# First layer of a four-block vision stack: scaling a pooled unit two steps behind its taps

## The diff under test

On VectorE the scaling of a unit moves from behind the next unit's taps into the taps two steps later (after tap 1), the low half of the same unit after tap 5, and the low relative parts from the next step into their own (from after tap 6 on, the rest behind the last tap). TensorE projects ahead of the transposes, and takes the variance of the unit before behind its taps; ScalarE pads ahead of copying the values and shifts after the square. The maxima of block 0 use four banks in place of two, and stand between the last scalings and low halves; two of them, in place of eight, come ahead of the last variance.

```diff
--- before.py
+++ after.py
@@ -305,8 +305,8 @@
             return sum(t == 2 for t, _ in POOL_UNITS[:u])
 
         REL_STEPS = {4: range(0, 4), 5: range(4, 10), 6: range(10, 16)}
-        LOW_AFTER_TAP = 4
-        FIRST_MAXIMA = 8
+        GAIN_AFTER_TAP, LOW_AFTER_TAP, REL_AFTER_TAP = 1, 5, 6
+        FIRST_MAXIMA = 2
 
         def rel_tiles(step):
 
@@ -323,7 +323,7 @@
 
         def bank_of_maximum(l, b, n):
 
-            return n % 2 if l == 0 and b == 0 else 6 + n % 2
+            return n % 4 if l == 0 and b == 0 else 6 + n % 2
 
         PLAIN_UNITS = {2: [(t, g) for t in (0, 1) for g in range(CH)],
                        3: [(t, g) for g in range(CH) for t in (0, 1)]}
@@ -606,12 +606,25 @@
                             pe.wait_ge(w_lo, w_count(0, POOL_UNITS[u][0]))
                         project(banks[:, c, :], *POOL_UNITS[u], c, lay["qkv_full"])
 
+                def variance(step):
+
+                    pe.wait_ge(lay["squared"], step)
+                    if step >= 2 and POOL_UNITS[step - 2][0] == 2:
+                        pe.wait_ge(lay["vt_read"], values_before(step - 1))
+                    elif step >= 2:
+                        pe.wait_ge(lay["logged"], step - 1)
+                    for c in range(NHALF):
+                        last = mm(banks[:, 2 + c, :], average[:, :], square[:, half(c)], True, True)
+                    last.then_inc(lay["var_full"], 1)
+
                 proj(0)
                 for u in range(units + 2):
 
                     transposed = u >= 2 and POOL_UNITS[u - 2][0] == 2
                     if rel_tiles(u - 1):
                         pe.wait_ge(lay["prep_read"], rel_tiles(u - 1)[-1] + 1)
+                    if u + 1 < units:
+                        proj(u + 1)
                     if transposed:
                         pe.wait_ge(lay["f_ready"], u - 1)
                         pe.wait_ge(lay["logged"], u - 1)
@@ -619,18 +632,8 @@
                             last = nc.tensor.transpose(banks[:, 2 + k // QT, chunk(k % QT)],
                                                        pooled[:, chunk(k)], ident[:, :])
                         last.then_inc(lay["vt_full"], 1)
-                    if u + 1 < units:
-                        proj(u + 1)
-                    if 1 <= u <= units:
-                        pe.wait_ge(lay["squared"], u)
-                        if transposed:
-                            pe.wait_ge(lay["vt_read"], values_before(u - 1))
-                        elif u >= 2:
-                            pe.wait_ge(lay["logged"], u - 1)
-                        for c in range(NHALF):
-                            last = mm(banks[:, 2 + c, :], average[:, :], square[:, half(c)], True, True)
-                        last.then_inc(lay["var_full"], 1)
                     if u == units:
+                        variance(u)
                         first_maxima_pass(range(FIRST_MAXIMA, MAX_TILES))
                     if u >= units:
                         continue
@@ -651,6 +654,8 @@
                                       i == PE_TAPS - PE_TAPS_OF_UNIT[u], False)
                     if PE_TAPS_OF_UNIT[u]:
                         last.then_inc(lay["taps_read"], 1)
+                    if u >= 1:
+                        variance(u)
                     for n in rel_tiles(u):
                         if n == 0:
                             pe.wait_ge(lay["table_lo"], 1)
@@ -675,6 +680,8 @@
             def first_maxima_pass(tiles):
 
                 for n in tiles:
+                    if n == 2:
+                        pe.wait_ge(L[0]["logged"], len(POOL_UNITS))
                     max_tile(0, 0, n)
 
             def group_ready(l, g):
@@ -696,7 +703,10 @@
 
                 lay = L[l]
                 j, tq, h = n // (NHALF * QT), n // NHALF % QT, n % NHALF
-                if MAX_TILES * b + n >= 2:
+                if l == 0 and b == 0:
+                    if n >= 4:
+                        pe.wait_ge(lay["max_read"], n - 3)
+                elif MAX_TILES * b + n >= 2:
                     pe.wait_ge(lay["max_read"], MAX_TILES * b + n - 1)
                 if l == 0 and b and b % NHALF == 0 and n == 0:
                     group_ready(0, b // NHALF)
@@ -1075,23 +1085,24 @@
                 pad(0)
                 weights_high(0, W_ORDER[0][2])
                 for u in range(units + 2):
+                    if u + 1 < units:
+                        pad(u + 1)
                     if u >= 2 and POOL_UNITS[u - 2][0] == 2:
                         act.wait_ge(lay["vt_full"], values_before(u - 1))
                         nc.scalar.activation(values[:, POOL_UNITS[u - 2][1], :, :], banks[:, 2:4, :], ACT.Copy)\
                             .then_inc(lay["vt_read"], 1)
-                    if u + 1 < units:
-                        pad(u + 1)
                     if 1 <= u <= units:
                         deviation(u - 1)
                         for n in rel_tiles(u):
                             relative_high(0, n, rel_bank(n))
-                        shift(u - 1)
                     if u < units:
                         act.wait_ge(lay["centered"], u + 1)
                         if u >= 1:
                             act.wait_ge(lay["var_full"], u)
                         d = 4 + 2 * (u % 2)
                         nc.scalar.activation(square, banks[:, d:d + 2, :], ACT.Square).then_inc(lay["squared"], 1)
+                    if 1 <= u <= units:
+                        shift(u - 1)
                     if 1 <= u <= units and POOL_UNITS[u - 1][0] != 2:
                         high(u - 1)
                     if u == CH - 1:
@@ -1298,7 +1309,7 @@
                                                    gain, rstd.rearrange("p (c n) -> p c n", c=NHALF),
                                                    ALU.mult, ALU.mult).then_inc(lay["scaled"], 1)
 
-                for u in range(units + 2):
+                for u in range(units):
                     if u < units:
                         t, g = POOL_UNITS[u]
                         dve.wait_ge(lay["padded"], NHALF * (u + 1))
@@ -1317,25 +1328,31 @@
                                     link(ins)
                                 else:
                                     ins.then_inc(lay["conved"], 1)
-                            if 1 <= tap <= len(rel_tiles(u - 1)):
-                                r = rel_tiles(u - 1)[tap - 1]
-                                relative_low(0, r, rel_bank(r))
+                            if tap == GAIN_AFTER_TAP and u >= 2:
+                                post(u - 2)
                             if tap == LOW_AFTER_TAP and u >= 2:
                                 low(u - 2)
+                            if REL_AFTER_TAP <= tap < n - 1 and rel_tiles(u):
+                                r = rel_tiles(u)[tap - REL_AFTER_TAP]
+                                relative_low(0, r, rel_bank(r))
+                        for r in rel_tiles(u)[n - 1 - REL_AFTER_TAP:]:
+                            relative_low(0, r, rel_bank(r))
                     if u == 0:
                         weights_low(0, W_ORDER[0][2])
-                    if u == units + 1:
-                        for n in range(FIRST_MAXIMA, FIRST_MAXIMA + GH):
-                            maximum(0, 0, n)
-                    if u >= units:
-                        low(u - 2)
-                    if u == units:
-                        for n in range(FIRST_MAXIMA):
-                            maximum(0, 0, n)
-                    if 1 <= u <= units:
-                        post(u - 1)
                     if u == CH:
                         table(0)
+                post(units - 2)
+                for n in range(2):
+                    maximum(0, 0, n)
+                low(units - 2)
+                for n in range(2, 6):
+                    maximum(0, 0, n)
+                post(units - 1)
+                for n in range(6, 12):
+                    maximum(0, 0, n)
+                low(units - 1)
+                for n in range(12, MAX_TILES):
+                    maximum(0, 0, n)
 
             def maximum(l, b, n):
                 lay = L[l]
@@ -1448,10 +1465,7 @@
                     nc.vector.tensor_tensor(o[:, b, :], o[:, b, :], q[:, b, :], ALU.add).then_inc(lay["o_ready"], 1)
 
                 scaled = o_scaled if l == 0 else lay["o_ready"]
-                if l == 0:
-                    for n in range(FIRST_MAXIMA + GH, MAX_TILES):
-                        maximum(0, 0, n)
-                else:
+                if l:
                     dve.wait_ge(lay["prep_read"], PREP_TILES[l])
                 negated(0)
                 for b in range(BLOCKS - 1):
```

## What the kernel has to compute

```python
x = x + _L0_conv_ref(_gn(x), ...)
x = x + _L1_conv_ref(_gn(x), ...)
x = x + _L2_conv_ref(_gn(x), ..., 12)
x = x + _L3_conv_ref(_gn(x), ...)

def _L0_conv_ref(x, w_qkv, b_qkv, w_pool_q, ...):
    qkv = x @ w_qkv.T + b_qkv
    ...
    q = layer_norm(dwconv3x3(q, w_pool_q), g_q, b_q)
    k = layer_norm(dwconv3x3(k, w_pool_k), g_k, b_k)
    v = layer_norm(dwconv3x3(v, w_pool_v), g_v, b_v)
    ...
    attn = jnp.einsum('bqc,bkc->bqk', qf * scale, kf)
    ...
    rel_h = jnp.einsum('bhwc,hkc->bhwk', r_q, Rh)
    rel_w = jnp.einsum('bhwc,wkc->bhwk', r_q, Rw)
    attn = attn.reshape(B * nh, H, W, H, W) + rel_h[:, :, :, :, None] + rel_w[:, :, :, None, :]
    attn = jax.nn.softmax(attn.reshape(B * nh, H * W, H * W), axis=-1)
    o = attn @ vf
    ...
    return o @ w_proj.T + b_proj
```

## Baseline

| | before |
|---|---|
| time, median of three runs | 1057.23 us (1054.48 to 1059.75) |
| the profiled execution | 1057.37 us, span 1055.6 us |
| PE busy | 935.9 us (89%) |
| DVE (VectorE) busy | 682.7 us (65%) |
| ACT (ScalarE) busy | 441.6 us (42%) |
| mean granted TensorE clock | 0.932 of full speed |

### Profiler output for the unedited kernel

One profiled execution on the slowest core, in us unless ns is written; L12 is line 12 of the kernel. 1 busy time (PEld: TensorE's weight loads), 2 busy tenths in 40 slices (PEclk: granted clock), 3 DMA queues, 4 the chain that ended last, 5 costly groups with the idle time before them and its releaser, 6 DMA issues.

```text
span 1055.6 us, 11967 instructions
## 1 busy us (share of the span) xinstructions
PE 935.9 (89%) x4786; PEld 356.8 (34%) x4786; DVE 682.7 (65%) x994; ACT 441.6 (42%) x493; POOL 486.1 (46%) x192
## 2 busy tenths in 40 slices
PE   3998685899999987997867899999997899999988
PEld 2345431233333224633533333333234332222223
DVE  4997656766666865226447776666636886767653
ACT  2464342155555540122220255555642215665571
POOL 0010002098888960000230289888940408777781
PEclk9999987599999998788988899999997989999999
DMA  6020442210000004000393000000020510000001
GB/s 209 1 70 21 60 68 65 81 41 12 3 10 11 11 11 153 1 0 0 90 139 71 8 1 12 12 3 10 13 78 22 146 35 1 12 9 5 11 18 64
DMA packets 33171, 41.84 MB, mean 40 GB/s; under 512 B 9600, under 2 KB 24272, under 8 KB 33116
## 3 DMA queue, kind: packets, MB, share of 16 engines
q1 hardware_dynamic: 29788, 33.21, 12.7%
q0 software_dynamic: 3328, 7.87, 4.1%
HBM read 14.79 MB, written 1.57 MB: 15 GB/s over the span
## 4 chain that ended last, share of the span: by engine, by line
PE 66%; DVE 21%; ACT 4%; SPq 3%; DMA 3%; issue 3%; DVEq 0%; ACTq 0%
PE banks L565 65%; DVE negmax_half L1343 6%; DVE probs L1315 5%; SPq L367 3%; DVE xn_o L1448 2%; DMA ka<-stage 2%; DVE xn_o L1468 1%; DMA average<-in_average 1%; ACT probs L1151 1%; DVE xn_o L1245 1%; DVE values L1402 1%; DMA qa<-rinv 1%; DVE stats L1485 1%; DVE probs L1313 1%; DVE values L1240 1%
## 5 line engine op out<-in xcount | busy, mean ns | idle before, releaser
L1343 DVE TENSOR_REDUCE negmax_half<-banks 128x1 f32<-128x512 f32 x576 | 374.3, 687 | 164.9 <-PE banks L565 162.6
L525 POOL TENSOR_TENSOR probs<-probs,arena 128x2048 f32<-128x2048 f32 x52 | 236.8, 4555 | 120.8 <-ACT arena L1151 114.4
L565 PE MATMUL banks<-ka,qa 96*128 96x512 f16 x576 | 232.1, 406 | 36.5 <-DVE negmax_half L1343 19.2
L565 PE MATMUL banks<-qa,ka 97*128 97x512 f16 x576 | 212.8, 387 | 2.8 <-ACT probs L1151 2.7
L1151 ACT ACTIVATE arena<-banks 128x1024 f32<-128x1024 f32 x136 | 137.8, 1024 | 95.9 <-PE banks L565 93.8
L565 PE MATMUL banks<-qb,kb 128*128 128x512 f16 x384 | 147.4, 384 | 0.0
L525 POOL TENSOR_TENSOR probs<-probs,stage 128x2048 f32<-128x2048 f32 x26 | 119.0, 4579 | 18.7 <-ACT stage L1151 15.2
L565 PEld LDWEIGHTS banks<-ka,qa 96*128 96x128 f16 x576 | 56.2, 99 | 190.3 <-DVE negmax_half L1343 139.1
L565 PE MATMUL banks<-xn_o,arena 128*128 128x512 f16 x378 | 96.9, 416 | 14.9 <-DVE xn_o L1245 14.1
L565 PEld LDWEIGHTS banks<-qa,ka 97*128 97x128 f16 x576 | 55.2, 99 | 133.7 <-ACT arena L1151 34.4
L1151 ACT ACTIVATE stage<-banks 128x1024 f32<-128x1024 f32 x64 | 65.2, 1025 | 43.1 <-PE banks L565 40.1
(11 more groups left out here) (178 smaller groups left out, 1014.7 us busy)
## 6 DMA issues: line engine op xcount, KB each, us to landing
qa<-rinv SPq DMA_DIRECT2D x15, 256.0 KB
probs<-in_wqkv SPq DMA_DIRECT2D x6, 576.0 KB, 5.6
ka<-stage SPq DMA_DIRECT2D x48, 64.0 KB, 2.2
qa<-in_wqkv SPq DMA_DIRECT2D x3, 576.0 KB, 8.9
wproj<-in_wproj SPq DMA_DIRECT2D x3, 576.0 KB, 3.9
ka<-in_onehot SPq DMA_DIRECT2D x12, 130.0 KB
x<-in_x SPq DMA_DIRECT2D x3, 512.0 KB, 4.3
kb<-in_onehot SPq DMA_DIRECT2D x12, 128.0 KB
```

What stands on the lines that cost most here:

```text
L525: nc.gpsimd.tensor_tensor(prob(l, b, 0), prob(l, b, 0), prob(l, b, t), ALU.add)\
L565: return nc.tensor.matmul(o, lhs, rhs, start=start, stop=stop, skip_group_check=True)
L1343: nc.vector.tensor_reduce(negmax_half[:, n // 2, n % 2:n % 2 + 1], banks[:, bank_of_maximum(l, b, n), :], AX.X, ALU.max, negate=True).then ...
```

## Forecast, written ahead of the run

The prediction took VectorE to set the pace in the first layer's units; 32.6 us of waits saved, less 14 us new waiting and 5 us for TensorE's clock, gave about 13.5 us net: 1043.5 us, between 1036 and 1053.

## Measured

The kernel now needs 1.6% less time.

| | before | changed |
|---|---|---|
| time, median | 1057.87 us (1054.48 to 1059.75) | 1040.19 us (1039.15 to 1041.20) |
| ratio, 95% interval | | 0.9836 (0.9808 to 0.9865) |
| span of the profiled execution | 1055.6 us | 1037.7 us |
| first tap of unit 0 to end of unit 8's taps | 30.62 to 161.55: 130.9 us | 29.77 to 148.94: 119.2 us |
| from there to the end of block 0's maxima | to 196.29: 34.7 us | to 177.16: 28.2 us |

The times are medians of four executions; the ratios are those of the means. At the end of unit 8's taps the same work lies behind VectorE in both kernels (the scalings and low halves of units 0 to 6, all relative parts), so the two stretches can be compared. The change takes 11.8 us from the first and 6.5 us from the second.

What follows compares the result with a forecast made beforehand.

Steps and rivals of the forecast that it cites:

- What bounds the units: First layer's units: VectorE sets the pace, its taps, scalings and low halves following almost without a gap; its work stays the same.
- What opens the chain: Before three scalings: scaling two steps behind gives variance, logarithm and exponential a step of taps, removing 5.55, 8.20 and 10.71 us.
- The relative parts as a pure cost: Three relative steps: VectorE must follow ScalarE's tiles, one every 1.96 us, adding 4.5, 3.5 and 2 us of new waiting.
- The waits at the end: Behind the last taps: waits of 3.14 us (high half) and 4.96 us (last scaling) go; 3 us come among first maxima.
- The clock: TensorE: 5 us allowed for a clock that may fall behind its gaps.
- the prediction's way to a slower kernel: Tiles, transposes and late variance line up on TensorE at lower clock; relative steps grow some 12 us; 1063 us; slower 0.07.
- The sum: Whole kernel: 32.6 us of waits off, 14 us of new waiting, 5 us for the clock; net gain about 13.5 us.

## Review

### Why the prediction was right in the time and wrong in the cause

The change made the kernel 17.7 us faster, 1057.87 to 1040.19 us. The main cause is that the low relative parts (VectorE's halves of the tiles for the relative positions, which free the banks that TensorE fills next) moved into their own step, in front of the point where TensorE waits for them. Put alone on the kernel before, this one move took it to 1045.49 us, 11.4 us under the 1056.86 us measured beside it (ratio 0.9895, 0.9869 to 0.9922). With the new order and banks of block 0's maxima added, and the scaling still right behind the next unit's taps, it took 1038.28 us, 0.9830 of the time before, as much as the whole change with 0.9836; so the rest, some 0.65% of the time, came with the maxima. Scaling two steps behind, which the change is named after, adds nothing to these two parts that these runs can tell.

- **What bounds the units: right.** The prediction said that VectorE sets the pace and that its waits are what can go. VectorE's busy time in the units, from the first tap to the end of unit 8's taps, was 104.3 us before and 104.6 us after, and the stretch went from 130.9 to 119.2 us.
- **What opens the chain: wrong.** The prediction said that scaling two steps behind gives variance, logarithm and exponential a whole step of taps to run in, and so takes away the waits of 5.55, 8.20 and 10.71 us before three scalings. With the relative parts put back in the next step and the scaling left two steps behind, VectorE still waited 21.3 us in these steps and the kernel took 1049.18 us. With the scaling put back and the relative parts in their own step, the scalings of units 4 and 5 waited for nothing and that of unit 6 for 2.6 us. Those waits named ScalarE's exponential, but the chain began earlier: TensorE stood idle for 2.65, 4.44 and 2.32 us at the head of the step until VectorE, up to seven taps into it, had written the last low relative parts of the step before. The prediction saw the transposes and the projection ahead of the variance, but not this wait ahead of them. All three queued behind it, so the end of the chain was tied to VectorE's own late work.
- **The relative parts as a pure cost: wrong in sign, right in size.** The prediction booked their own step only as new waiting, 4.5, 3.5 and 2 us. Measured were 4.5, 3.2 and 1.7 us. But the same move freed TensorE at the head of the next step, and that is the gain.
- **What the scaling two steps behind does.** It pays for the order that came with it. With the relative parts in their own step, the new order of TensorE and ScalarE and the scaling one step behind, the units took 124.6 us; with the old order 118.0 and 119.7 us in two kernels; with the new order and the scaling two steps behind 119.2 us. In time, with the relative parts in their own step, the maxima as changed and the scaling one step behind, the kernel took 1048.04 us with the new order and 1038.28 us with the old one; the scaling two steps behind brings the new order back to 1040.19 us. The variance behind TensorE's taps comes later, and the scaling is moved back by enough to bear it.
- **The waits at the end: right in size, not by the scaling, and one gain left out.** The prediction had 8.1 us of waiting around the last scaling and low half go and 3 us come among the first maxima. Measured were 8.1 us before and 3.8 us after among the maxima, with 0.2 us at the scaling ahead of them. The prediction gave this to the scaling too; but with the scaling one step behind and only the maxima and the relative parts moved, the stretch from there to the end of the maxima took 27.4 us (28.2 us with the whole change, 34.1 us with the relative parts alone). What took the waits away is the order of the maxima: with two banks in the changed kernel, 3.8 us of waiting stood among them as well. The four banks were not in the sum: the last twenty maxima went from 13.83 to 12.05 us, and with two banks in the changed kernel the maxima took 2.2 us longer. Together with the 4.3 us of waits that is the 6.5 us by which this stretch got shorter.
- **The clock: the wrong way in the units.** The prediction took off 5 us for a TensorE clock that may fall behind its gaps, without a row for it. The granted clock of the units rose from 0.93 to 1.00, and the prediction's way to a slower kernel, relative steps some 12 us longer at a lower clock, did not come. Before, the projections behind the waits of 2.65, 4.44 and 2.32 us took 5.12, 5.51 and 5.74 us; in the changed kernel these projections took 4.05, 4.05 and 4.06 us. In the kernel before, TensorE never stops from 40 to 90 us, and 1.00 of full speed (2.4 GHz) was granted; from 180 to 200 us, after it had waited again and again for the maxima, 0.50 (1.2 GHz) was. The Trainium skill (TensorE: Matmul & The Clock Gate, Part 1: The HAM clock gate) states that the array's clock is at half rate by default and that activity releases it; the trace agrees in these two stretches.
- **The sum.** 32.6 us of waits off, 14 us back and 5 us for the clock gave 13.5 us. Measured in the trace, first tap to end of the maxima went from 165.7 to 147.4 us, 18.3 us: the 14 us of new waits came out as 14.8 us, with 1.6 us more before the first scaling that nobody counted, the clock took nothing in this stretch, and the maxima themselves, 21.9 us before and 19.5 us after, gave about 2.4 us; by these terms it is 18.6 us. The measured time lies inside the predicted range, 3.3 us under the predicted 1043.5 us; the clock's allowance alone is more than that distance, so the closeness is in part luck. The sum held because it counted VectorE's waits of the whole change, whatever took them away; it would have failed for either part alone, since by the same terms the own step alone would have been a loss, and it gained 11.4 us.

On the way to the end of the kernel the gain grew and shrank a little: 19.1 us at the end of block 0's maxima (0.85 us of it an earlier first tap), 20.3 us at the end of the first layer, 17.5 us late in the second layer, 17.9 us in the span.

What stays open: the scaling two steps behind with TensorE's old order was not tried. Nor do the runs show why the granted clock fell where it did: with the relative parts alone moved it was 0.63 over the centering that took 3.11 us and 1.00 over the projection behind it, and with the maxima moved too it was 0.69 over that projection, which made the units 119.7 us instead of 118.0 us.

### What to carry to other kernels

A wait is named after the last link of a chain. Before another step is given to the chain, follow it back to its first link: on an engine that works in order, one wait at the head of a step delays all that is queued behind it, and here moving sixteen instructions of 0.56 us each was worth 11.4 us. When a change has several parts, try each of them on the kernel before as well as taking each out of the changed one: taking out the scaling cost 8 us and taking out the relative parts 9 us, which looks like two halves, and only the kernel before with parts of the change showed that one of them merely paid for the order that came with it.

### What the runs showed of the hardware

A maximum of 128x512 from PSUM reads 0.69 us in the profile in all kernels, but twenty of them took 13.83 us with two banks and 12.05 us with four. With two, TensorE stood idle for some 0.19 us before each pair of matmuls until a bank was read, and the maxima came 0.69 us apart in the mean; with four they follow each other 0.60 us apart. There VectorE sets the pace and not TensorE: the last sixteen matmuls started at 165.83 us and ended 9.57 us later, at 175.40 us, while the last maximum ended at 177.13 us and, at 0.69 us, started a microsecond after its matmul's end; and VectorE was busy from 166 to 175 us without a gap.

The Trainium skill (Perfetto Trace Analysis, Per-instruction lifecycle) states that the wait for semaphores falls outside the window that the profiler reports for an instruction; the traces agree, a scaling reading 1.28 us both after 10.71 us of waiting and after none.

The second layer, which the change doesn't touch, gave back 2.8 us: three stretches of it took 20.1, 20.2 and 17.1 us before and 20.9, 20.9 and 18.4 us after, at a lower granted clock. Windows of the first and the last of these stretches, before and then changed:

```profile
411.90:432.00 20.10, 15.29 (x77) 15.15 (x78) 4.02 (x16) 1.55 (x2) 0.00 (x0) 0.56 0.09 28
...
452.20:469.30 17.10, 17.10 (x27) 5.43 (x25) 4.78 (x7) 3.26 (x3) 0.00 (x0) 0.70 0.00 0
```

```profile
391.60:412.50 20.90, 16.09 (x77) 15.95 (x78) 4.01 (x15) 1.55 (x2) 0.00 (x0) 0.53 0.10 28
...
433.40:451.80 18.40, 18.40 (x27) 6.30 (x25) 4.78 (x7) 3.27 (x3) 0.00 (x0) 0.63 0.00 0
```

The granted clock fell from 0.56, 0.93 and 0.70 to 0.53, 0.90 and 0.63. Why isn't shown; what TensorE does there is the same, only earlier.
